# Expert weights of a mixture-of-experts layer: two transfers per slot tile from the input instead of one from a scratch copy

## The diff under test

`expert_blocks` and the three copies that fill it go. For every slot tile the engine issues two transfers from the input `expert_w`, whose block of an expert is 128 x 192: the gate matrix (128 rows of 256 bytes, 32 KB) and the down matrix (64 rows of 512 bytes, 32 KB) into the half of the partitions that this tile uses. The semaphores count two completions per tile. All else, the distance of four groups among it, stays.

```diff
-        expert_blocks = nc.dram_tensor("expert_blocks", (NE * P, EW), F32).ap()
...
-        c_ew = [[signal(f"c_ew{h}{p}", (48, 16)[h], GSTEPS, start=(START, 0)[h]) for p in range(UNROLL)] for h in range(2)]
+        c_ew = [[signal(f"c_ew{h}{p}", (96, 32)[h], GSTEPS, start=(START, 0)[h]) for p in range(UNROLL)] for h in range(2)]
...
             for q, e in zip(tiles, experts):
-                eng.dma_start(EWB[:, p, q], expert_blocks[bass.ds(e * P, P), :]).then_inc(c_ew[q // 3][p].sem, 16)
+                eng.dma_start(EWB[:, p, q, 0:INTER], a["expert_w"][bass.ds(e * P, P), 0:INTER]).then_inc(c_ew[q // 3][p].sem, 16)
+                lo = INTER * (q % 2)
+                eng.dma_start(EWB[lo:lo + INTER, p, q, INTER:EW], a["expert_w"][bass.ds(e * P, INTER), INTER:EW]).then_inc(c_ew[q // 3][p].sem, 16)
...
-            sp.wait_ge(blocked, 48)
...
-            sp.wait_ge(loaded, 16 * (FIRST_WEIGHTS + 1))
-            whole = a["expert_w"].rearrange("(e p) c -> e p c", p=P)
-            block_of = expert_blocks.rearrange("(e p) c -> e p c", p=P)
-            sp.dma_start(block_of[:, 0:INTER], whole[:, 0:INTER]).then_inc(blocked, 16)
-            sp.dma_start(block_of[:, INTER:, 0:INTER], whole[:, INTER:, 0:INTER]).then_inc(blocked, 16)
-            sp.dma_start(block_of[:, INTER:, INTER:], whole[:, 0:INTER, INTER:]).then_inc(blocked, 16)
```

More of the change, by code:

```diff
@@ L1529, in program @@
         cleared = semaphore("cleared")
-        blocked = semaphore("blocked")
         e_saved = signal("e_saved", 16)
@@ L1819, in moe_gpsimd @@
             pool.wait_ge(o_expert.sem, o_expert.at(run, 0))
-            pool.wait_ge(blocked, 48)
             for p in range(3):
```

## The computation

```python
logits = x @ router_w.T + expert_bias[None, :]
probs = jax.nn.sigmoid(logits)
top_w, top_idx = jax.lax.top_k(probs, TOP_K)            # TOP_K = 8 of 160
...
h1 = jax.nn.silu(jnp.einsum('th,eih->eti', x, w_gate))  # w_gate: 160 x 64 x 128
h1w = h1 * combine.T[:, :, None]
routed = jnp.einsum('eti,ehi->th', h1w, w_down)         # w_down: 160 x 128 x 64
shared = jax.nn.silu(x @ w_gate_shared.T) @ w_down_shared.T
return (routed + shared).reshape(B, S, H)
```

## The kernel as it stood

| what | value |
| --- | --- |
| median of 3 runs | 3612.26 us (3604.95 to 3612.7) |
| the profiled execution's own time | 3607.35 us |
| its span | 3605.7 us |
| granted TensorE clock, mean of the span | 0.66 |
| weight transfers from `expert_blocks`, SyncE / GpSimd | 624 / 208, 96 KB each |
| packets of all queues | 242591, 317.45 MB |

### Profiler output for the unedited kernel

How to read it: one execution, slowest core, us unless ns; L and a number is a source line. 1 busy time by engine, 2 the same in 40 slices (tenths; PEclk the granted TensorE clock), 3 DMA queues, 4 the chain that set the end, 5 groups by cost and what they waited for, 6 DMA issues and landing times.

```text
span 3605.7 us, 45261 instructions
## 1 busy us (share of the span) xinstructions
PE 1546.3 (43%) x12104; PEld 992.7 (28%) x12104; DVE 1471.2 (41%) x4847; ACT 887.4 (25%) x1554; POOL 1305.4 (36%) x1626
## 2 busy tenths in 40 slices
PE   4772000267722232530002767313112365798975
PEld 3551000145510111420001545201000242445543
DVE  3565443222222443663342222225322255666745
ACT  4630000132311111200000323101247611434442
POOL 1004666533355655046665333566630011000000
PEclk9965555598865555655555888655555556798995
DMA  8701111498941111011113999511110000000000
GB/s 259 266 18 40 50 49 49 131 287 281 287 133 39 42 39 36 15 39 48 49 49 105 286 288 286 155 44 44 47 28 3 2 0 0 1 1 1 2 1 23
DMA packets 242591, 317.45 MB, mean 88 GB/s; under 512 B 51536, under 2 KB 168224, under 8 KB 242336
## 3 DMA queue, kind: packets, MB, share of 16 engines
q0 software_dynamic: 59392, 142.17, 13.4%
q1 hardware_dynamic: 152112, 117.40, 10.6%
q10 hardware_dynamic: 30992, 56.64, 4.2%
HBM read 193.89 MB, written 137.36 MB: 92 GB/s over the span
## 4 chain that ended last, share of the span: by engine, by line
PE 24%; issue 19%; DVE 19%; another core or an unknown queue 11%; ACT 10%; SPq 7%; DMA 6%; POOL 3%; DVEq 1%; ACTq 0%; POOLq 0%
DMA arena<-expert_blocks 6%; ACT arena L970 5%; DVE arena L1676 4%; SPq L1839 4%; SPq L1843 3%; PE psum L447 2%; DVE X L1717 2%; PE psum L1956 2%; PE psum L1947 2%; PE psum L1366 2%; PE psum L1347 1%; PE psum L431 1%; POOL slot_rows L1808 1%; PE psum L426 1%
## 5 line engine op out<-in xcount | busy, mean ns | idle before, releaser
L1808 POOL DMA_INDIRECT slot_rows<-arena,SLOTS_NOW x512 | 494.9, 967 | 310.6 <-issue 176.7
L1731 POOL DMA_INDIRECT arena<-slot_results,SLOTS_NOW x512 | 490.4, 958 | 307.4 <-issue 169.8
L1762 ACT ACTIVATE arena<-psum 128x512 f32<-128x512 f32 x208 | 124.2, 597 | 1031.5 <-PE psum L1937 1029.5
L1690 DVE COPY arena<-psum 128x512 f32<-128x512 f32 x208 | 143.8, 692 | 556.4 <-PE psum L1956 556.4
L168 POOL TENSOR_SCALAR rstd<-mv 128x4 f32<-128x4 f32 x48 | 9.3, 193 | 986.1 <-DVE mv L576 985.6
L1931 PE MATMUL psum<-arena,w_other_tokens 128*128 x64 | 20.1, 314 | 683.0 <-DVE arena L1655 501.1
L601 PE MATMUL psum<-ident,XN 128*128 128x128 f32 x256 | 60.4, 381 | 494.8 <-DVE XN L589 245.6
L1947 PE MATMUL psum<-arena 128*64 128x128 f32 x1664 | 165.4, 327 | 189.9 <-DMA arena<-expert_blocks 177.4
L1843 POOL DMA_DIRECT2D arena<-expert_blocks x208 | 113.6, 546 | 360.9 <-issue 354.2
L1717 DVE SCALAR_TENSOR_TENSOR X<-arena,W,X 128x128 f32 (+1 forms) x512 | 180.5, 353 | 120.5 <-remote 42.7
L1676 DVE SCALAR_TENSOR_TENSOR arena<-arena,S 128x160 bf16<-128x160 f32 x512 | 170.9, 385 | 95.1 <-issue 94.1
(11 more groups left out here) (233 smaller groups left out, 3527.9 us busy)
## 6 DMA issues: line engine op xcount, KB each, us to landing
arena<-expert_blocks SPq DMA_DIRECT2D x624, 96.0 KB
arena<-slot_rows POOLq DMA_DIRECT2D x208, 256.0 KB, 4.6
slot_results<-arena ACTq DMA_DIRECT2D x208, 256.0 KB, 4.2
slot_rows<-zeros SPq DMA_DIRECT2D x1, 26624.0 KB, 89.0
arena<-expert_blocks POOLq DMA_DIRECT2D x208, 96.0 KB, 3.8
slot_rows<-arena,SLOTS_NOW POOLq DMA_INDIRECT x512
arena<-slot_results,SLOTS_NOW POOLq DMA_INDIRECT x512
expert_blocks<-in_expert_w SPq DMA_DIRECT2D x1, 7680.0 KB, 26.7
```

Of the source, the lines that this page charges most:

```text
L1690: dve.tensor_copy(YSB[:, p].rearrange("p (c h) d -> p h c d", h=2), psum[:, first:first + 2, 0:256].rearrange("p h (c d) -> p h c d", c=2) ...
L1731: pool.indirect_dma_start(out=GATHERED[:, j, k], out_offset=None, in_=slot_results, in_offset=bass.IndirectOffsetOnAxis(ap=SLOTS_NOW[:, j, ...
L1762: act.activation(XSBT[:, p], psum[:, p % 2, :], ACT.Copy).then_inc(c_xt.sem, 1)
L1808: pool.indirect_dma_start(out=slot_rows, out_offset=bass.IndirectOffsetOnAxis(ap=SLOTS_NOW[:, j, k:k + 1], axis=0), in_=XNS[:, j], in_offs ...
```

## Forecast, written ahead of the run

SyncE's queue was taken to bound both expert stages: 100 groups each, growing from 3.23 to 4.3 us, add 107 us per stage, 214 us in all; 3612 plus 214 gives 3826 us, range 3750 to 3885.

## Measured

Change in run time: +9.7%.

| what | before | after |
| --- | --- | --- |
| median of 8 runs | 3606.0 us (3600.01 to 3612.7) | 3955.12 us (3950.59 to 3961.66) |
| ratio after / before | | 1.0967, 95% interval 1.0954 to 1.0981 |
| the profiled execution: its own time, its span | 3607.35 us, 3605.7 us | 3943.95 us, 3942.2 us |
| first / second expert stage | 336 / 337 us | 509 / 510 us |
| bytes of all queues | 317.45 MB | 274.54 MB |

The change is 349 us slower (3955.12 - 3606.0) although it moves 43 MB less. The busy time by stage of the changed kernel, with columns as in the earlier trace rows: the stretch of the first expert stage, the part between, the second stage, the rest.

A forecast was written before the change was run, and what follows sets the result against it.

The forecast's parts named there:

- The chain runs through SyncE although the DMA engines are busy: Expert stages: SyncE's queue needs about 2.9 us of each 3.23 us group, then 4.3 to 4.5 us, setting the period.
- The copies at the start count for nothing: Program start: the removed copies overlap with the first layer and end long before their reader, so 0 us gained.
- Three more issues are added and all six stand 0.52 us apart: SyncE, expert stages: three added issues per group at 0.52 us each, 1.56 us, spacing unchanged for smaller transfers.
- The register load becomes a little shorter: SyncE's load of three expert numbers, median 1.15 us, may shorten with less busy DMA engines; so 4.3 us a group.
- Waits and branches of 0.2 us a group: SyncE, expert stages: some 0.2 us per group besides the register load and the issues.
- GpSimd's added issue is covered: Expert stages: GpSimd's added issue is hidden by SyncE's longer period and adds no time.
- The named way to the other side: Expert stages: register load 0.67 us, issue spacing halved, landing 1 us sooner; saves 70 us, 3542 us; faster: chance 0.04.

## Afterwards

### Why the prediction was wrong: the mechanism held, one term was too small

The main cause of the 349 us is SyncE's instruction queue in the two expert stages. Before the change SyncE worked for about 3.0 us in each period of 3.20 us: one load of expert numbers into registers, three issues, and the instructions between them (in 280 us it stood waiting for 18.4 us, about 0.2 us a group). With six issues a group takes 4.94 us, SyncE waits for no engine any more, and in the group read from the chain of waits every piece is SyncE's. Two stages of 104 groups each became 173 us longer. That SyncE's time alone is enough was shown with untouched transfers: two more register loads per group made the kernel before 224 us slower (3833.66 against 3609.93 us). That the short rows or the input as their place are not the cause was shown twice: the old 96 KB blocks fetched in two halves of 64 rows took 4004.55 us, and the two new transfers taken from contiguous copies took 3962.23 us, as slow as the changed kernel.

Point by point:

- The chain runs through SyncE although the DMA engines are busy, so that SyncE sets the period whatever the smaller transfers land in: right. The DMA share fell from 0.90 to 0.56 and the landing of GpSimd's weight transfers from 3.9 to 2.1 us, and the stages grew all the same. The Trainium skill, page "DMA: Bandwidth & Descriptors", section "Anatomy of one DMA — SWDGE (gpsimd) path", gives a transfer issued by GpSimd a fixed part of about 2.0 us and a part that grows with the bytes, which its figure makes 0.08 us for 32 KB, an estimate; the 2.1 us here agree with it. For the 96 KB of before the same figures give an estimate of 2.2 us, and the trace shows 3.9 us at a DMA share of 0.92, so for a busy stage like that one the measurement decides.
- The copies at the start count for nothing: right. The first expert stage begins at 690 us in both kernels, and with copies in the program again the time stayed at 3962.23 us.
- Three more issues are added and all six stand 0.52 us apart, a spacing that comes from instructions and not from bytes and so is unchanged for the smaller transfers: this step failed. Six issues took 3.78 us in the chain of the changed kernel (901.46 to 905.24 us), 0.63 us each. Bytes did not matter, as assumed: an issue of 128 rows took 0.33 us with 96, 48 and 32 KB. The number of rows did: a transfer of 64 rows issues in 0.47 to 0.48 us, and one of 128 rows right behind one of 64 in 0.43 us. The down matrix has 64 rows. The test: the old block in halves of 128 rows took 3846.69 us with issues of 333 ns, in halves of 64 rows 4004.55 us with issues of 469 ns, at the same bytes and the same number of issues. So with six issues at the price that the forecast had taken, the time comes near its 3826 us. The excess of 0.11 us, six times per group in 200 groups, is 132 us; the forecast of 3826 us missed by 129 us.
- The register load becomes a little shorter: right in direction, and more than counted. Its median went from 1.15 to 0.68 us. The forecast had counted about 1.0 us (4.3 less six times 0.52 less 0.2 for waits and branches), so this gave back 0.2 to 0.3 us a group.
- Waits and branches of 0.2 us a group: too small. About 0.4 to 0.5 us were left for them (4.94 less 3.78 less 0.68 to 0.79), and the one group of the kernel before that the forecast read already had 0.57 us (3.10 us from load to load, less 0.97 and three times 0.52). This miss and that of the register load nearly cancel, by chance; that is why the issues alone account for the gap.
- GpSimd's added issue is covered: consistent with the chain, which is on SyncE's lines, and with GpSimd's busy time of 169 in 509 us of the stage; no run took it away alone.
- The named way to the other side, issues at half the spacing for transfers called half-size: it went the other way. The new transfers have a third of the old block's bytes each (32 KB of 96 KB), and that of the down matrix issued more slowly than the whole block.

With the down transfers left out of the loop, three issues per group and 32 KB each, the kernel took 3536.99 us. So fewer bytes at an unchanged number of issues do pay in these stages, by 69 us here (3606.28 - 3536.99), and the rows show where SyncE gained: its register load shortened to a median of 0.74 us from 1.15 us, and from 720 to 1000 us it stood waiting for 0.5 us in place of 18.4 us. With the second issue per tile the same kernel takes 3955 us.

TensorE's granted clock, as a mean over the first stage, in which it stood partly at 2.4 and partly at 1.2 GHz in either kernel, fell from 0.85 to 0.59, while the engine's busy share fell from 0.70 (234 of 336 us) to 0.62 (317 of 509 us). Its matmuls got longer, but the two of its lines that the chain names hold 0.8% each there, so the lower clock did not lengthen the stage.

### What to carry to other kernels

A queue that only issues transfers is a resource with a period of its own: add up its register loads, issues and gaps per step and put that sum beside the step, before bytes or landing times. Here the sum was within a tenth of the step (3.0 of 3.2 us), and taking a third of the weights' bytes away at the price of a second issue per tile cost 9.7% of the time. Take the price of an issue from a transfer of the same number of rows in the trace; one of other rows may not stand for it.

### What the runs showed of the hardware

- A transfer of SyncE with 64 rows takes longer to issue than one with 128: 469 ns against 333 ns from the same copy (rows of 768 and 384 bytes), and 128 rows of 256 bytes took 333 ns too. A 128-row issue that follows a 64-row one took about 430 ns (0.41 to 0.43 us in the chain). Why is not shown. On GpSimd the issue of 64 rows was not longer: 532 ns against 554 ns for 128 rows in the changed kernel.
- The load of three expert numbers into SyncE's registers took 0.66 to 0.67 us at its shortest in every kernel and had medians from 0.67 to 1.15 us. The Trainium skill, page "DMA: Bandwidth & Descriptors", section "Latency and other measured facts", puts the floor of a `tensor_load` at about 600 ns; SyncE's loads agree with it, but GpSimd's loads of one expert number took 0.28 us at their shortest, below that floor, so there the measurement decides. What lengthens SyncE's load stays open: the DMA share does not order it (median 1.01 us at a share of 0.74 with the 128-row halves, 0.74 us at 0.80 with the gate transfers alone).
